# Attention with the queries on the partitions and the softmax along the rows, probabilities turned by TensorE, in a masked attention and causal convolution kernel

### Which function is being tuned?

```python
xt = transpose(x)                                   # tokens x channels
q = xt @ Wq.T                                       # 8 heads of 64
scores = (q_h @ q_h.T) / sqrt(64)                   # the queries are keys and values too
logits = (scores * cmask + (1 - cmask) * -1e30) * rmask
attn = softmax(logits, axis=-1)                     # masked queries: uniform, the mean of the values
out = (attn @ q_h, heads joined) @ Wo.T
x = x + transpose(out)
x = x + causal_conv(x, cond)                        # 8 taps along the channels, taps and groups per token
```

### What was edited?

The short program is reordered. There are 20 units: a tile of 128 queries and a pair of heads each, the last four with 64 queries of both heads stacked on the partitions (`joint`). Queries lie on the partitions and the 576 keys along the row, in two banks for each head, so a full unit's scores fill the four score banks. One VectorE instruction for each head adds the mask, writes the scores back and takes their minimum after scaling by a negative number; one ScalarE instruction for each head exponentiates and sums the row. TensorE turns the probabilities (four tiles of a head into a bank each, the fifth, 64 keys wide, into a free part of the score banks), ScalarE copies both heads' four tiles by one instruction and the fifth ones by another, and the context product reads the copy. The inverted sums are spread over 128 columns, turned by TensorE (R) and applied by VectorE. The matmuls for the maxima, the shifts and the denominators and GpSimd's sums are gone, and the input transposes use the transpose mode with the identity in place of diagonals of the validity. Cut to its core (lines left empty are dropped):

```diff
+def joint(n):
+    return n >= (NT - 1) * PAIRS
+def exps_to(n):
...
+        beside = {0: [(("Q", 1, 1), (O_BANK,)), (("V", 0, 0), (N_BANK,)), (("V", 0, 1), (4,))],
+                  1: [(("Q", 2, 1), (4,))],
+                  2: [(("Q", 3, 1), (4,))],
+                  3: [(("V", 3, 1), (4,))],
+                  4: [(("MEAN",), (N_BANK,))],
+                  5: [(("MB",), (N_BANK,))],
+                  6: [(("W", 0), (N_BANK,))],
+                  8: [(("C", 0), (N_BANK,))],
+                  10: [(("W", 1), (N_BANK,))],
+                  13: [(("W", 2), (N_BANK,))],
+                  15: [(("C", 2), (N_BANK,))],
+                  17: [(("W", 3), (N_BANK,))]}
+        behind = {1: [(("V", 1, 0), (N_BANK,)), (("V", 1, 1), (5,))],
+                  2: [(("V", 2, 0), (N_BANK,)), (("V", 2, 1), (5,))],
+                  3: [(("F",), (N_BANK,))]}
...
+        for n in range(UNITS):
+            row = [(("S", n), (0, 1, 2, 3) if not joint(n) else (2 * (n % 2), 2 * (n % 2) + 1))]
+            if n:
+                row += self._probabilities(n - 1)[:1] + between.get(n, []) + self._probabilities(n - 1)[1:]
+                row += [(("R", n - 1), (O_BANK,))] + beside.get(n, []) + [(("O", n - 1), (O_BANK,))]
+            else:
+                row += beside.get(n, [])
+            row += behind.get(n, [])
+            for key, regions in row:
+                self._add(key, regions)
...
         r.v = sb("v", [P, PAIRS, WIDE])
-        r.prob = sb("prob", [P, PROBS, 2, 3 * P])
-        r.prob_sum = sb("prob_sum", [P, 2, 2, 3 * P])
-        r.raw = m.x_by_channel[:, DC - 1, 0:2 * 3 * P].rearrange("p (n q) -> p n q", n=2)
+        r.prob = sb("prob", [P, 2, 2, SHORT])
+        r.turned = sb("turned", [P, 2, WIDE])
+        r.ctx_hi, r.ctx_lo = sb("ctx_hi", [P, 2, PAIRS, P], F32R), sb("ctx_lo", [P, 2, PAIRS, P], F32R)
+        r.last_queries = sb("last_queries", [P, PAIRS, 2, P], F32R)
+        r.mask_row = sb("mask_row", [P, SHORT])
+        r.neg_max, r.sums, r.recip = sb("neg_max", [P, 2, 2]), sb("sums", [P, 2, 2]), sb("recip", [P, 2, 2])
+        r.shares, r.spread = sb("shares", [P, 2, P]), sb("spread", [P, P])
         r.product = m.x_by_channel[:, 0:2, :].rearrange("p c t -> p (c t)")[:, 0:PRODUCTS * D].rearrange(
             "p (n d) -> p n d", d=D)
...
+        return nc.tensor.matmul(out, rows, m.ident[:], start=True, stop=True, is_transpose=True)
...
-        s = claim_pair(("M", u, i, a))
-        pe.wait_ge(m.q_high, order.done(("Q", p, 0 if a == 0 and (i + 1) * P <= HALF else 1)))
-        pe.wait_ge(m.blanked, 3)
-        for hh in range(2):
-            high = r.q_parts[hh * DK:(hh + 1) * DK, p, 1, :]
-            last = nc.tensor.matmul(s[:, hh, 0:HALF], high[:, i * P:(i + 1) * P], high[:, a * HALF:(a + 1) * HALF],
-                                    start=True, stop=True)
-        made(last, ("M", u, i, a))
...
-    def scores(u, i):
-        p, (q0, q1) = u % PAIRS, queries_of(u)
-        if i == 0:
-            taken(("Q", p, 1))
-            taken(("SH", u))
...
-        keys, queries = slice(i * P, (i + 1) * P), slice(q0, q1)
-        for n in range(4):
+    def scores(n):
+        t, p = unit(n)
+        taken(("Q", p, 1))
+        claim(("S", n))
+        if n:
+            wait(pe, m.fifth_taken, n - 2)
+            turn_fifth(n - 1)
+        if joint(n):
+            pe.wait_ge(m.last_ready, 2 * (p + 1))
+        s = m.pairs[order.pair(n)]
+        for term, (own, other) in enumerate(((1, 1), (1, 0), (0, 1))):
+            for a in range(2):
+                keys = slice(a * HALF, (a + 1) * HALF)
+                flags = {"start": term == 0, "stop": term == 2}
+                if joint(n):
+                    last = nc.tensor.matmul(s[:, a, 0:HALF], r.last_queries[:, p, own, :],
+                                            r.q_parts[:, p, other, keys], **flags)
+                else:
+                    for hh in range(2):
+                        rows = slice(hh * DK, (hh + 1) * DK)
+                        last = nc.tensor.matmul(m.pairs[hh][:, a, 0:HALF], r.q_parts[rows, p, own, t * P:(t + 1) * P],
+                                                r.q_parts[rows, p, other, keys], **flags)
+        made(last, ("S", n))
+    def turn_probabilities(key):
+        n, first = key[1], claim(key)
+        for hh in range(1 if joint(n) else 2):
+            s = m.banks[X_PAIR + hh] if hh else first
+            pe.wait_ge(m.exps, exps_to(n) if joint(n) else exps_to(n) - 1 + hh)
+            for i in range(NT - 1):
+                last = turn(s[:, i * P:(i + 1) * P], r.prob[:, n % 2, hh, i * P:(i + 1) * P])
+        made(last, key)
+    def turn_fifth(n):
+        pe.wait_ge(m.exps, exps_to(n))
+        for hh in range(1 if joint(n) else 2):
+            last = turn(m.pairs[order.pair(n + 1)][0:DK, hh, FIFTH:BANK], r.prob[:, n % 2, hh, (NT - 1) * P:SHORT])
+        return last
+    def spread(n):
+        s = claim(("R", n))
+        if joint(n):
+            pe.wait_ge(m.inverted, n + 1)
+            rows = r.recip[:, n % 2, 0:1].to_broadcast([P, P])
+        else:
+            pe.wait_ge(m.widened, n + 1)
+            rows = r.shares[:, n % 2, :]
+        made(turn(s[:, P:2 * P], rows), ("R", n))
+    def context(n):
+        t, p = unit(n)
+        s = claim(("O", n))
+        if t == 0:
+            taken(("V", p, 1))
+        taken(("PA", n))
+        pe.wait_ge(m.fifth_taken, n + 1)
+        for i in range(NT):
+            rows = slice(0, P if i < NT - 1 else DK)
             for hh in range(2):
-                rows = slice(hh * DK, (hh + 1) * DK)
-                low, high = r.q_parts[rows, p, 0, :], r.q_parts[rows, p, 1, :]
-                w, x = ((high[:, keys], high[:, queries]), (high[:, keys], low[:, queries]),
-                        (low[:, keys], high[:, queries]), (r.pick[rows, :], r.shift[rows, u % 2, 0:q1 - q0]))[n]
-                last = nc.tensor.matmul(s[:, hh, 0:q1 - q0], w, x, start=n == 0, stop=n == 3)
-        made(last, ("S", u, i))
...
-    def context(u, i):
-        p, (q0, q1) = u % PAIRS, queries_of(u)
-        if i == 0:
-            claim(("O", u))
-            if u < PAIRS:
-                taken(("V", p, 1))
-        taken(("S", u, i))
-        for hh in range(2):
-            last = nc.tensor.matmul(m.banks[O_BANK][hh * DK:(hh + 1) * DK, 0:q1 - q0],
-                                    r.v[:, p, i * P + hh * DK:i * P + (hh + 1) * DK],
-                                    r.prob[:, (u * NT + i) % PROBS, hh, 0:q1 - q0], start=i == 0, stop=i == NT - 1)
-        last.then_inc(m.contexts, 1)
...
+    for n in range(UNITS):
+        for key in order.units[n]:
+            work(key)
+        if ("C", 0) in order.units[n] or ("C", 2) in order.units[n]:
+            convolve_part(order.side[n][0][1], 1)
+    last = UNITS - 1
+    output_rows(NT - 1, range(2))
+    turn_probabilities(("PA", last))
+    pe.wait_ge(m.fifth_taken, last - 1)
+    turn_fifth(last).then_inc(m.made["X"], 1)
+    output_rows(NT - 1, [2])
+    spread(last)
+    context(last)
+    output_rows(NT - 1, [3])
+    convolve_part(NT - 1, 0)
+    convolve_part(NT - 1, 1)
...
-    def probabilities(u, i):
-        nq, step = queries_of(u)[1] - queries_of(u)[0], u * NT + i
-        act.wait_ge(m.made["S"], order.done(("S", u, i)))
-        s = m.pairs[order.banks["S", u, i][0] // 2]
-        if step >= PROBS:
-            act.wait_ge(m.contexts, step - PROBS + 1)
-            act.wait_ge(m.summed, summed_to(*divmod(step - PROBS, NT)))
-        taken(nc.scalar.activation(r.prob[:, step % PROBS, :, 0:nq], s[:, :, 0:nq], ACT.Exp,
-                                   bias=m.tail[:, i:i + 1], scale=SCALE), ("S", u, i))
...
+    def probabilities(n):
+        for hh in range(1 if joint(n) else 2):
+            act.wait_ge(m.maxima_taken, exps_to(n) if joint(n) else exps_to(n) - 1 + hh)
+            s = m.pairs[order.pair(n) + hh]
+            nc.scalar.activation(r.prob[:, n % 2, hh, :].rearrange("p (a k) -> p a k", a=2), s[:, :, 0:HALF], ACT.Exp,
+                                 bias=r.neg_max[:, n % 2, hh:hh + 1], scale=-1.0,
+                                 accum_out=r.sums[:, n % 2, hh:hh + 1]).then_inc(m.exps, 1)
+            if n and hh == 0:
+                copy_fifth(n - 1)
+    def copy_turned(key):
+        s, heads = made(key), slice(0, 1 if joint(key[1]) else 2)
+        s = s.rearrange("p (h n) -> p h n", h=1) if joint(key[1]) else m.pairs[X_PAIR // 2]
+        taken(nc.scalar.activation(r.turned[:, heads, 0:(NT - 1) * P], s, ACT.Copy), key)
+    def copy_fifth(n):
+        heads = slice(0, 1 if joint(n) else 2)
+        nc.scalar.activation(r.turned[0:DK, heads, (NT - 1) * P:NT * P], m.pairs[order.pair(n + 1)][0:DK, heads, FIFTH:BANK],
+                             ACT.Copy).then_inc(m.fifth_taken, 1)
...
+    def high_of_context(n):
+        t, p = unit(n)
+        nq = DK if joint(n) else P
+        if t > 1 and p == 0:
+            act.wait_ge(m.made["W"], order.done(("W", t - 2)))
```

(179 more changed lines are left out.)

328 lines of the change are left out of this document (92 added, 236 removed).

### What did one profiled run look like?

The page is one execution under the profiler, slowest core; times in us unless marked ns, Lnnn a source line. Parts: engine busy times, 40 slices in busy tenths (PEclk is TensorE's granted clock), DMA queues, the critical chain, the costliest instruction groups (busy, mean ns, idle before and its releaser), DMA issues.

```text
span 169.9 us, 2687 instructions; the slowest of 8 cores (167.6 to 169.9 us)
## 1 busy us (share of the span) xinstructions
PE 141.3 (83%) x986; PEld 99.4 (58%) x986; DVE 113.0 (66%) x189; ACT 77.3 (45%) x152; POOL 89.6 (53%) x78
## 2 busy tenths in 40 slices
PE   0899797897999998999999987589999849769930
PEld 0458786795865554564564555367777637448810
DVE  6866458624455359825935949824999899993970
ACT  3364312237394152664778694921634880200210
POOL 5272000040818845738699898960975298840230
PEclk9999999659999999999999999858999996969996
DMA  3556599900002400000000000000000002031022
GB/s 72 176 166 145 175 265 281 267 12 0 0 0 67 125 0 2 0 4 0 0 0 4 2 0 0 4 0 0 2 4 0 0 2 104 23 123 62 4 98 98
DMA packets 3571, 9.71 MB, mean 57 GB/s; under 512 B 480, under 2 KB 480, under 8 KB 3552
## 3 DMA queue, kind: packets, MB, share of 16 engines
q1 hardware_dynamic: 2272, 5.25, 10.8%
q0 software_dynamic: 1280, 4.23, 8.0%
HBM read 7.38 MB, written 2.10 MB: 56 GB/s over the span
## 4 chain that ended last, share of the span: by engine, by line
PE 53%; DVE 31%; issue 5%; DMA 3%; POOL 2%; ACT 2%; POOLq 0%; DVEq 0%; ACTq 0%
PE pair L1306 9%; DVE neg_max_short L1591 8%; DVE bank L1610 8%; DVE weights_then_rows L1646 7%; PE pair L1238 7%; PE bank L1277 7%; PE pair L1324 7%; PE bank L1216 5%; PE pair L1266 4%; PE pair L1216 4%; DMA xg<-x_rows,token_at 3%; PE bank L1293 3%; PE bank L1338 2%; PE pair L1226 2%; DVE bank L1613 2%
## 5 line engine op out<-in xcount | busy, mean ns | idle before, releaser
L1764 POOL TENSOR_TENSOR prob_sum_short<-prob_sum_short,prob_short 128x768 f32<-128x768 f32 (+1 forms) x23 | 33.7, 1467 | 31.8 <-ACT prob_short L1440 29.8
L1591 DVE TENSOR_REDUCE neg_max_short<-pair 128x2 f32<-128x576 f32 x40 | 29.9, 756 | 18.8 <-PE pair L1238 18.6
L1440 ACT ACTIVATE prob_short<-pair,tail 128x768 f32<-128x768 f32 (+1 forms) x40 | 28.7, 739 | 29.5 <-PE pair L1266 29.3
L1646 DVE SCALAR_TENSOR_TENSOR weights_then_rows<-xg,weights_then_rows 128x512 f32<-128x512 f32 x28 | 29.3, 1072 | 0.4
L1266 PE MATMUL pair<-q_parts_short 64*128 64x384 f32 (+1 forms) x240 | 25.5, 321 | 2.2 <-ACT prob_short L1440 1.6
L1277 PE MATMUL bank<-prob_short,v_short 128*64 128x384 f32 (+1 forms) x160 | 24.6, 421 | 0.0
L1764 POOL TENSOR_TENSOR prob_sum_short<-prob_short 128x768 f32<-128x768 f32 (+1 forms) x8 | 11.8, 1472 | 22.3 <-ACT prob_short L1440 22.3
L1266 PEld LDWEIGHTS pair<-q_parts_short 64*128 64x128 f32 x240 | 19.0, 193 | 7.5 <-issue 4.7
L1238 PE MATMUL pair<-q_parts_short 64*128 64x288 f32 x80 | 15.4, 398 | 7.1 <-DVE neg_max_short L1591 5.3
L1238 PEld LDWEIGHTS pair<-q_parts_short 64*128 64x128 f32 x80 | 7.7, 193 | 18.8 <-DVE neg_max_short L1591 12.3
L1610 DVE RECIPROCAL bank<-bank 128x384 f32<-128x384 f32 (+1 forms) x8 | 15.7, 1964 | 3.5 <-PE bank L1293 3.4
(11 more groups left out here) (125 smaller groups left out, 241.1 us busy)
## 6 DMA issues: line engine op xcount, KB each, us to landing
x_by_channel<-x SPq DMA_DIRECT2D x2, 1024.0 KB, 8.5
weights_then_rows<-wqT SPq DMA_DIRECT2D x1, 1024.0 KB, 6.9
weights_then_rows<-woT SPq DMA_DIRECT2D x1, 1024.0 KB, 13.3
wo_by_row<-wo SPq DMA_DIRECT2D x1, 1024.0 KB, 15.5
xg<-x_rows,token_at POOLq DMA_INDIRECT x8, 3.7
out<-weights_then_rows,token_at POOLq DMA_INDIRECT x8, 2.7
mask<-maskT SPq DMA_DIRECT2D x1, 4.0 KB, 1.8
```

What stands on the lines that cost most here:

```text
L1440: taken(nc.scalar.activation(r.prob[:, step % PROBS, :, 0:nq], s[:, :, 0:nq], ACT.Exp, bias=m.tail[:, i:i + 1], scale=SCALE), ("S", u, i))
L1591: taken(nc.vector.tensor_reduce(r.neg_max[:, u % 2, a, :, i - tiles_of(u)[0]], s[:, :, 0:HALF], AX.X, ALU.max, negate=True), ("M", u, i, a))
L1646: ins = nc.vector.scalar_tensor_tensor(y, m.xg[:, j, tap:tap + D], m.xg[:, j, PAD + D + tap:PAD + D + tap + 1], y, ALU.mult, ALU.add)
L1764: nc.gpsimd.tensor_tensor(total, first, r.prob[:, step % PROBS, :, 0:nq], ALU.add).then_inc(m.summed, 1)
```

### How fast was the old version?

| | |
|---|---|
| median of 3 runs | 172.55 us (171.38 to 173.67) |
| profiled execution, its own time | 172.01 us |
| its span, slowest core (all cores) | 169.9 us (167.6 to 169.9) |
| TensorE matmul (PE) busy | 141.3 us, 83% |
| VectorE (DVE) busy | 113.0 us, 66% |
| ScalarE (ACT) busy | 77.3 us, 45% |
| GpSimd (POOL) busy | 89.6 us, 53% |
| chain that ended last | PE 53%, DVE 31%, issue 5% |
| mean granted TensorE clock | 0.932 of full speed |

### What did the forecast say?

TensorE was the bound before; after the change the serial order decides: 118 us for 16 full units, 18 joint, 24 start, 9 other work, 13 tail give 182; 6 for the clock and 2 outside the span make 190 us, range 175 to 208.

### Did it help?

Run time went up by 25.2%.

The changed kernel takes 215.5 us (214.9 to 216.25, four runs) where the kernel before takes 172.06 us in the same series: the ratio is 1.252, with a 95% interval from 1.24 to 1.2645. It is slower by 43 us. The forecast had the direction, but its 190 us (175 to 208) fell 25.5 us short.

A forecast was written before the change was run, and what follows sets the result against it.

The forecast's parts named there:

- the direction: Whole kernel: slower, chance 0.73, against 0.12 for the same and 0.15 for faster.
- The loop: Full unit's serial loop of scores, minimum, exponentials, copies, context and handovers: 7.4 us, 118 for 16 units.
- The joint unit without other work: The four joint units: about 4.6 us each, adding 18 us.
- the first scores: Start of the attention: the first scores begin at about 24 us.
- the scores: In a full unit's loop: 12 matmuls of 288 columns, 1.44 us at the rate of eight of 384 in 1.28.
- The exponentials with the read of their sums: In a full unit's loop on ScalarE: two of 576 columns, 0.93 us each with the read of the sum.
- Work that should have lain in the gaps: TensorE's gaps: values, means and convolutions that don't fit in them add 9 us.
- The tail: Behind the last unit: 13 us.
- its 6 for the clock: TensorE idles 2 to 3 us in most loops, where its clock earlier fell to half: 6 us added.
- The rival that the clock alone costs the time: Rival in the experiments: TensorE's lower clock costs the time, whatever the order; no chance given.
- TensorE's work: TensorE's busy time over the kernel: 115 to 125 us after 141, as maxima, shifts and denominators go.
- the prediction had it unchanged: VectorE's busy time: stays near 113 us, minima costing what maxima did, small inversions replacing long reciprocals.

### Why the direction was right and the size wrong

**The main cause** of the 43 us is the order of the work, not its amount. The changed kernel's TensorE goes once per unit, in program order, through a loop that leaves it waiting: scores, VectorE's minimum, two exponentials and two copies on ScalarE, context, next scores. The next unit's scores stand behind the context in the list, and they fill all four score banks (the runs changed the list, not the banks). Two runs show that this order is the cause. With the copy of the turned probabilities made a second time into an unused place, the kernel went from 215.5 to 232.8 us, and the copy's 0.91 us stood whole in the chain of most units, with ScalarE busy for 45% of the span. And with the same instructions in another order (the context one unit later, and the output products, convolutions and ScalarE's copies moved so that they fall into the gaps) the kernel, called reordered below, took 180.0 us: some 35 of the 43 us that the change had cost.

**The loop: right in its links, and in its sum partly by luck.** The prediction summed a full unit to 7.4 us from the durations of before. The five units without other work, 7, 9, 11, 12 and 14, took 6.9 to 8.0 us, 7.3 in the mean. The joint unit without other work took 4.7 us (forecast 4.6), and the first scores began at 24.3 us (forecast 24). But where TensorE's clock held, a unit took 6.5 to 6.6 us, so the links had been priced 0.8 too long, and the lowered clock made up for it. One such price is that of the scores: their 1.44 us came from eight matmuls in 1.28 us, which the kernel before ran at half the clock (third figure from the right):

```profile
31.50:33.50 2.00, 2.00 (x14) 1.91 (x16) 1.20 (x3) 0.28 (x1) 0.00 (x0) 0.50 0.93 292
```

At a clock of 1 the unit's scores took 1.06 us, at 0.50 they took 1.81. The exponentials with the read of their sums were priced at 1.86 us and took 1.55.

**Work that should have lain in the gaps: the step that failed.** The prediction allowed 9 us for values, means, convolutions and output products that do not fit in TensorE's gaps. From the first scores to the first joint unit's scores there are 141.2 us; unit 0 with 4.9 and fifteen units at 7.3 make 114, so 27 us are other work, and the joint unit with an output product has another 5.7: some 33 us after 9. Of these, 8 lie in units 1 to 4 (projections, values and a mean), 18 in the units of the first convolution and of two output products (8, 10 and 17), and 6 in those of another convolution and product (13 and 15). It was not asked whether that work's own inputs come before the gap. In units 8, 10 and 17 they did not: the last tap diagonals, and the emptying of the PSUM bank that the convolution had held, stood in ScalarE's list behind the very copy that TensorE was waiting for. With those ScalarE instructions moved ahead, these units fell from 14.5, 12.5 and 10.4 to 10.9, 8.0 and 7.4 us, on a core at a like clock (0.757 after 0.772): 11 of the 18 us. Its place in TensorE's own list counts as well: with the context one unit later and ScalarE's order changed, moving this work ahead of the turned sums took the kernel from 194.6 to 180.0 us. How the rest of the 33 us divides was not tried.

**The tail: mis-sized too.** From the end of the last unit's loop, at 191.3 us, to the end of the span there are 23 us; the forecast was 13, with no terms given. The last output product and convolution run there at a clock of 0.60 (in the 5 us from 190 and in those from 200; chain of the changed kernel):

```profile
191.35 2.86 PE bank L1288 x6
...
201.23 5.79 PE pair L1306 x16
```

Both are TensorE's own work. The 16 matmuls of a convolution had taken 3.94 us in the chain of the kernel before, at a clock of 1.00, so in the convolution alone the clock explains some 2 of the 10 us; the rest is open. Together: from the first scores to the end, the forecast had 164 us with its 6 for the clock (118, 18, 9, 13 and 6), and 190 were measured. That is 24 more for the other work and 10 more for the tail, less the 6 of the clock, which lie inside the measured terms, and less about 2 in the units themselves (unit 0 took 4.9 us).

**The clock: right in kind, too small.** The prediction added 6 us for the lower clock behind TensorE's waits. Where the waits were filled with products that nobody reads, core 1 rose from 0.772 to 0.919 and ended at 203.4 instead of 214.5 us: the clock is worth about 11. Four cores that ran the unfilled kernel at 0.879 to 0.887 in other executions ended at 204.6 to 204.8 us, which agrees. The rival that the clock alone costs the time falls with it, since the kernel at that clock is still far above the 169.3 us that core 1 of the kernel before takes at 0.931. The reordered kernel needs no filling: its core 1 runs at 0.925 and ends at 176.4 us. So at a like clock the loss on core 1 splits into 11 us of clock, 27 us of order (203.4 to 176.4), and 7 us that no run here explains. The 180 transposes of the probabilities do not lower the clock by themselves, since the reordered kernel makes the same ones. The Trainium skill, "TensorE: Matmul & The Clock Gate", section "HAM oscillation — how this bites in real kernels", tells of a loop in which a wait for a DMA in every turn brings the clock down each time. The trace of core 1 agrees for waits on ScalarE: behind each of the five units without other work the next scores took 1.77 to 1.81 us, behind units 4, 5, 6, 8, 10 and 13, which have some, 1.17 to 1.18, and 0.50 was granted in the 5 us that follow a stretch in which TensorE was busy for 2.70 of 5. It is not so on every core: on core 4 the scores behind units 7 and 9 took 1.05 and 1.06 us.

**TensorE's work did not shrink.** The prediction estimated its busy time at 115 to 125 us after 141, as maxima, shifts and denominators go; it named the transposes but gave them no price. In the reordered kernel, at 0.918, it is 143.6 us, after 141.3 at 0.932. Two groups there (line, operation, shapes, count; busy us, mean ns):

```profile
L1277 PE MATMUL bank<-turned_short,v_short 128*64 128x128 f32 (+3 forms) x400 | 29.0, 284 | 2.3 <-DVE spread_short L1595 2.3
L1170 PE MATMUL pair<-ident,prob_short 128*128 128x128 f32 (+1 forms) x180 | 28.1, 286 | 1.6 <-ACT prob_short L1407 0.9 <-DVE q_parts_short L1557 0.6
```

The transposes of the probabilities are 28.1 us of new work, and the context in pieces of 128 columns is 29.0 after 24.6 in pieces of 384 and 192. That uses up most of what left: 15.4 us of maxima, 16.6 of shifts and 5.7 of denominators. So the change had nothing to give on the engine that the prediction took as the bound. What it saved lay on GpSimd (89.6 to 42.0 us), which had 2% of the chain, and on VectorE (113.0 to 99.9 us; the prediction had it unchanged), whose part of the chain fell from 31% to 9% without making up for the loop.

**What stays open.** The last 7 to 9 us between the reordered kernel and the kernel before were not isolated. VectorE's convolution steps are 7.7% of the reordered chain, and the tail got no shorter: the last scores start 28.7 us before the end, as against 27.9 in the changed kernel. Neither was tried by itself.

### What carries over to other kernels?

When a step that used to be read as it lay is turned and copied, write down each engine's list in program order and follow one unit around it: the loop's length is the sum of the links that wait for each other, and an engine that is busy for 43% of the span can stand in every turn of it. Work meant for a gap fills it only if its own inputs come before the gap, so look for what they stand behind in the other engines' lists. A wait of TensorE can be paid twice, as on core 1 here: by its length and by the lower clock behind it. And before a duration is carried over from a trace, look at the clock that was granted in that stretch.

### What did the runs show that was not expected?

VectorE's convolution step, unchanged in form (28 of 128x512), fell from a mean of 1,072 ns to 783 ns when GpSimd's sums went. That the whole fall comes from this is not shown. The copy that widens the inverted sums shows such a delay by itself, on VectorE's and GpSimd's timeline of the changed kernel:

```profile
88.68 1.11 DVE L1584 COPY shares_short<-recip_short 128x128 f32<-128x128 f32 x1
...
94.11 0.23 DVE L1584 COPY shares_short<-recip_short 128x128 f32<-128x128 f32 x1
```
```profile
88.35 1.36 POOL L1737 TENSOR_TENSOR weights_then_rows<-weights_then_rows,x_by_channel 128x512 f32<-128x512 f32 x1 [7.73 <-ACT x_by_channel L1466]
94.71 1.26 POOL L1737 TENSOR_TENSOR weights_then_rows<-weights_then_rows,x_by_channel 128x512 f32<-128x512 f32 x1 [5.01 <-ACT x_by_channel L1466]
```

The first copy began during an addition on GpSimd (88.35 to 89.71) and ended at 89.79, just behind it; the second met none and took 0.23 us. The Trainium skill, "SBUF — State Buffer", section "SBUF: two separate sides", says that the two engines share a pair of ports, and that of a GpSimd instruction and a VectorE instruction of certain kinds the one that starts first holds the pair for its whole length, while the other waits; these rows agree.
